# Another order of the same instructions on all five queues of a gated cross-attention and FFN block

## What was changed

The lists of SyncE, GpSimd, ScalarE, VectorE and TensorE for the opening, the slot and the ending are put in another order. Each call does what it did; a wait written ahead of a call on TensorE's list moves with it. The diff changes about 500 lines of lists; below are the slots of SyncE, GpSimd, ScalarE, VectorE and TensorE, in this order, and a stretch of TensorE's ending. The opening and the rest of the ending are reordered in the same manner, the spare matmuls of TensorE's opening among them.

```diff
--- before.py
+++ after.py
...
                 def slot(b):
                     spread_k_lo(b + 1, 2)
                     spread_k_lo(b + 1, 3)
                     store_x1(b - 2)
                     spread_k_hi(b + 1, 3)
+                    store_xq(b - 3)
+                    spread_q_hi(b + 2, 0)
                     move_weights(b + 1)
                     load_residual(b - 1)
+                    spread_q_lo(b + 2, 0)
+                    spread_q_hi(b + 2, 1)
+                    spread_k_hi(b + 2, 0)
+                    spread_k_hi(b + 2, 1)
+                    spread_k_hi(b + 2, 2)
+                    spread_q_lo(b + 2, 1)
+                    spread_q_hi(b + 2, 2)
+                    spread_k_lo(b + 2, 0)
+                    spread_q_lo(b + 2, 2)
+                    spread_q_lo(b + 2, 3)
+                    load_rows(b + 4)
+                    spread_q_hi(b + 2, 3)
                     load_context(b + 3)
-                    spread_q_hi(b + 2, 0)
-                    spread_q_lo(b + 2, 0)
-                    spread_q_lo(b + 2, 1)
-                    spread_k_hi(b + 2, 0)
-                    spread_k_lo(b + 2, 0)
-                    store_xq(b - 3)
-                    spread_q_lo(b + 2, 2)
-                    spread_q_hi(b + 2, 1)
-                    load_rows(b + 4)
+                    load_weights(b + 3)
                     spread_k_lo(b + 2, 1)
-                    spread_q_hi(b + 2, 2)
-                    spread_q_hi(b + 2, 3)
-                    spread_k_hi(b + 2, 1)
-                    spread_q_lo(b + 2, 3)
-                    spread_k_hi(b + 2, 2)
-                    load_weights(b + 3)
...
                 def slot(b):
                     select(b, 0)
+                    add_blocks(b, 0)
+                    rsqrt1(b + 3)
                     split_context(b + 2)
-                    add_blocks(b, 0)
                     select(b, 1)
                     add_blocks(b, 1)
-                    rsqrt1(b + 3)
                     select(b, 2)
                     add_blocks(b, 2)
                     select(b, 3)
                     add_blocks(b, 3)
                     low_k(b + 2, 0)
+                    low_k(b + 2, 1)
                     select(b, 4)
+                    low_t(b + 3, 0)
+                    quantise(b - 2, 0)
                     add_blocks(b, 4)
-                    low_k(b + 2, 1)
                     select(b, 5)
                     add_blocks(b, 5)
-                    low_t(b + 3, 0)
                     select(b, 6)
+                    add_blocks(b, 6)
+                    select(b, 7)
+                    add_blocks(b, 7)
                     low_t(b + 3, 1)
-                    select(b, 7)
-                    add_blocks(b, 6)
-                    add_blocks(b, 7)
-                    quantise(b - 2, 0)
                     quantise(b - 2, 1)
+                    weights(b + 2)
                     rsqrt2(b - 1)
-                    weights(b + 2)
...
                 def slot(b):
                     exps(b, 0)
                     copy_v(b + 1, 1)
                     norm2(b - 2, 0)
-                    norm2(b - 2, 1)
                     exps(b, 1)
                     high_q(b + 2, 0)
+                    norm2(b - 2, 1)
+                    norm1(b + 3, 0)
                     high_o(b - 1, 0)
                     high_q(b + 2, 1)
                     exps(b, 2)
-                    norm1(b + 3, 0)
                     exps(b, 3)
+                    norm1(b + 3, 1)
                     high_k(b + 2, 0)
-                    high_o(b - 1, 1)
                     copy_k(b + 2, 0)
+                    copy_u(b, 0)
                     exps(b, 4)
                     high_k(b + 2, 1)
                     copy_k(b + 2, 1)
-                    copy_u(b, 0)
-                    norm1(b + 3, 1)
+                    high_o(b - 1, 1)
                     high_t(b + 3, 0)
+                    copy_t(b + 3, 0)
                     exps(b, 5)
-                    copy_t(b + 3, 0)
+                    high_t(b + 3, 1)
+                    copy_t(b + 3, 1)
                     copy_u(b, 1)
                     exps(b, 6)
-                    high_t(b + 3, 1)
-                    copy_t(b + 3, 1)
                     exps(b, 7)
+                    copy_u(b, 2)
                     if b + 1 == B - 2:
                         copy_steps()
+                    weights(b + 2)
                     copy_rows(b + 1)
                     move_rows(b + 1)
                     if b + 1 == B - 2:
                         store_steps()
-                    copy_u(b, 2)
-                    weights(b + 2)
+                    copy_u(b, 3)
                     copy_v(b + 2, 0)
-                    copy_u(b, 3)
...
                 def slot(b):
+                    measure_x(b + 3)
                     normalise(b - 1, 0)
                     normalise(b - 1, 1)
-                    measure_x(b + 3)
                     maxima(b + 1, 0)
                     maxima(b + 1, 1)
                     split_q(b + 2, 0)
@@ -1356,12 +1376,17 @@
                     maxima(b + 1, 4)
                     maxima(b + 1, 5)
                     split_q(b + 2, 1)
-                    for h in range(6, 10):
-                        maxima(b + 1, h)
+                    maxima(b + 1, 6)
+                    maxima(b + 1, 7)
+                    maxima(b + 1, 8)
+                    maxima(b + 1, 9)
                     step(b - 2, 0)
                     maxima(b + 1, 10)
                     maxima(b + 1, 11)
                     low_o(b - 1, 1)
+                    if b + 2 == PIECES - 1:
+                        dve.tensor_scalar(w_scale[:, W1T:NW], w_scale[:, W1T:NW], gates[:, 1:2], None,
+                                          ALU.mult).then_inc(s["gate_step"], 1)
                     maxima(b + 1, 12)
                     maxima(b + 1, 13)
                     step(b - 2, 1)
@@ -1369,104 +1394,109 @@
                     maxima(b + 1, 15)
                     negate(b + 1)
                     weigh_rows(b + 2)
-                    if b + 2 == PIECES - 1:
-                        dve.tensor_scalar(w_scale[:, W1T:NW], w_scale[:, W1T:NW], gates[:, 1:2], None,
-                                          ALU.mult).then_inc(s["gate_step"], 1)
                     residual(b - 1, 0)
+                    measure(b - 1, 0)
                     residual(b - 1, 1)
-                    measure(b - 1, 0)
-                    measure(b - 1, 1)
                     reciprocals(b)
                     split_reciprocals(b)
+                    measure(b - 1, 1)
...
@@ -1856,30 +1886,30 @@
                     weigh(b, 0)
                     scores(b + 1, 6)
                     scores(b + 1, 7)
+                    keys(b + 2, 1)
                     score_pair(b, 4)
-                    keys(b + 2, 1)
                     scores(b + 1, 8)
                     scores(b + 1, 9)
                     output(b - 1, 0, 0)
                     scores(b + 1, 10)
-                    transposed(b + 3, 0)
                     scores(b + 1, 11)
                     score_pair(b, 5)
+                    transposed(b + 3, 0)
                     weigh(b, 1)
                     scores(b + 1, 12)
                     scores(b + 1, 13)
-                    score_pair(b, 6)
                     transposed(b + 3, 1)
                     output(b - 1, 0, 1)
                     scores(b + 1, 14)
+                    score_pair(b, 6)
                     scores(b + 1, 15)
+                    output(b - 1, 1, 0)
                     score_pair(b, 7)
-                    output(b - 1, 1, 0)
                     maxima_rows(b + 1)
+                    weigh(b, 2)
                     output(b - 1, 1, 1)
-                    weigh(b, 2)
+                    weigh(b, 3)
                     queries(b + 3, 0)
-                    weigh(b, 3)
                     values(b + 2, 0)
                     queries(b + 3, 1)
 
...
-                    output(B - 3, 1, 0)
                     weigh(B - 2, 3)
                     output(B - 3, 1, 1)
                     pe.wait_ge(s["u_copied"], GROUPS * (B - 2) + 4)
                     gate_up(0, 0, 0, 4)
+                    score_pair(B - 1, 0)
                     pe.wait_ge(s["mt_copied"], B - 1 + 1)
                     gate_up(0, 0, 1, 0)
                     pe.wait_ge(s["x1_done"], 2 * (B - 3) + 2)
                     gate_up(0, 1, 0, 6)
-                    score_pair(B - 1, 0)
                     pe.wait_ge(s["max_done"], 2 * NHEAD * (B - 1) + 32)
                     broadcast(B - 2, 0)
+                    score_pair(B - 1, 1)
                     pe.wait_ge(s["x1_done"], 2 * (B - 3) + 1)
                     gate_up(0, 1, 1, 7)
+                    pe.wait_ge(f["a_done"], 1)
+                    gate_up(0, 2, 0, 4)
                     pe.wait_ge(f["c_done"], 1)
                     broadcast(B - 2, 1)
-                    score_pair(B - 1, 1)
```

(94 more changed lines are left out.)

419 lines of the change are left out of this document (208 added, 211 removed).

## The program it belongs to

```python
# x 16 x 256 x 512, ctx 16 x 256 x 128, 16 heads of 32, inner width 1408; all float32
x = x + tanh(g_xattn) * xattn(layernorm(x), ctx, Wq, Wkv, Wout)
x = x + tanh(g_ffn) * ffn(layernorm(x), w_gate_up, w_down)

def xattn(q, latent_kv, Wq, Wkv, Wout):
    qp = q @ Wq.T
    k, v = split(latent_kv @ Wkv.T, 2, axis=-1)           # heads of 32
    scores = einsum('bhqd,bhkd->bhqk', qh, kh) / sqrt(32)
    scores = where(causal, scores, finfo.min)
    out = einsum('bhqk,bhkd->bhqd', softmax(scores), vh)
    return merge_heads(out) @ Wout.T

def ffn(x, w_gate_up, w_down):                            # 8-bit steps per row, kept as float
    gate, up = split(quant(x) @ quant(w_gate_up).T)
    return quant(silu(gate) * up) @ quant(w_down).T
```

## Where the time went without the edit

| | before |
|---|---|
| median of 3 runs, us | 739.97 |
| the runs, us | 746.11, 739.97, 739.68 |
| span of the profiled execution, us | 739.9 |
| time of the profiled execution by the same clock as the runs | not given; the span stands for it |
| TensorE busy, us (share) | 712.1 (96%) |
| VectorE | 608.2 (82%) |
| ScalarE | 418.9 (57%) |
| GpSimd | 572.4 (77%) |
| DMA packets, MB, mean rate | 137983, 137.59 MB, 186 GB/s |

### Profiler output for the unedited kernel

One profiled execution on the slowest core, in us unless ns is written; L12 is line 12 of the kernel. 1 busy time (PEld: TensorE's weight loads), 2 busy tenths in 40 slices (PEclk: granted clock), 3 DMA queues, 4 the chain that ended last, 5 costly groups with the idle time before them and its releaser, 6 DMA issues. The chain is left out here.

```text
span 739.9 us, 17134 instructions
## 1 busy us (share of the span) xinstructions
PE 712.1 (96%) x5401; PEld 513.4 (69%) x5401; DVE 608.2 (82%) x1900; ACT 418.9 (57%) x658; POOL 572.4 (77%) x763
## 2 busy tenths in 40 slices
PE   4989999999999999999999998999999999999996
PEld 3877888879888888888888786665444444444442
DVE  5576878888888787787788877779999999999994
ACT  5456658668577567576586575265453443443431
POOL 6438768787787787787787876469889888888884
PEclk9999999999999999999999999999999999999999
DMA  8895977876877877778778659954466665655657
GB/s 254 199 247 144 248 165 220 225 192 202 223 199 203 225 203 209 202 216 220 170 223 243 164 154 212 276 139 114 87 157 147 155 157 129 157 133 144 155 122 207
DMA packets 137983, 137.59 MB, mean 186 GB/s; under 512 B 90381, under 2 KB 99879, under 8 KB 137767
## 3 DMA queue, kind: packets, MB, share of 16 engines
q1 hardware_dynamic: 136832, 135.97, 71.8%
q10 hardware_dynamic: 1063, 0.54, 0.4%
HBM read 40.24 MB, written 25.31 MB: 89 GB/s over the span
## 5 line engine op out<-in xcount | busy, mean ns | idle before, releaser
L1229 DVE CUSTOM_DVE_ANT_0 junk<-psum,mask 128x128 f32<-128x128 f32 (+1 forms) x512 | 152.3, 353 | 42.3 <-PE psum L1598 41.5
L2050 PE MATMUL psum<-w1q,xqb 128*128 128x512 bf16 (+1 forms) x768 | 158.8, 362 | 0.0
L615 POOL TENSOR_SCALAR_AFFINE_SELECT prob<-prob 128x512 f32<-128x512 f32 x128 | 85.7, 670 | 68.5 <-ACT prob L924 67.3
L924 ACT ACTIVATE prob<-psum 128x768 f32<-128x768 f32 x128 | 103.7, 810 | 59.0 <-PE psum L1691 57.1
L798 POOL TENSOR_TENSOR hidden<-hidden 128x512 f32<-128x512 f32 (+1 forms) x94 | 111.0, 1197 | 29.2 <-ACT hidden L1141 29.2
L2050 PEld LDWEIGHTS psum<-w1q,xqb 128*128 128x128 bf16 x768 | 74.0, 98 | 79.9 <-issue 1.9
L1146 ACT ACTIVATE hidden<-hidden,round_bias,hinv 128x1408 f32<-128x1408 f32 x31 | 48.4, 1561 | 103.4 <-DVE hinv L1516 103.4
L623 POOL TENSOR_TENSOR prob<-prob 128x256 f32<-128x256 f32 x128 | 94.5, 745 | 6.2
L2060 PE MATMUL psum<-w2q,hqT 128*128 128x512 bf16 x341 | 78.7, 379 | 0.0
L1645 PE MATMUL psum<-xT_hi,wq_hi 128*128 128x256 f32 x256 | 75.3, 294 | 0.5 <-POOL xT_lo L630 0.5
L1598 PE MATMUL psum<-heads 96*128 96x256 f32 x256 | 75.0, 334 | 0.0
(11 more groups left out here) (131 smaller groups left out, 1796.2 us busy)
## 6 DMA issues: line engine op xcount, KB each, us to landing
heads<-k_hi SPq DMA_DIRECT2D x128, 128.0 KB, 4.0
heads<-q_hi SPq DMA_DIRECT2D x128, 128.0 KB, 4.0
xln<-x_dram SPq DMA_DIRECT2D x16, 512.0 KB, 4.7
heads<-k_lo SPq DMA_DIRECT2D x64, 128.0 KB, 4.2
heads<-q_lo SPq DMA_DIRECT2D x64, 128.0 KB, 3.0
x<-x_dram SPq DMA_DIRECT2D x16, 512.0 KB, 4.4
x_scratch<-x SPq DMA_DIRECT2D x16, 512.0 KB, 4.9
x1b<-x_scratch SPq DMA_DIRECT2D x32, 256.0 KB, 3.4
```

The source lines that it names most:

```text
L615: pool.affine_select(out=blk, in_=blk, compare_op=ALU.is_ge, fill=0.0, base=0, pattern=[[0, 4], [1, P]], channel_multiplier=-1).then_inc(s ...
L924: act.activation(prob[:, g % 2, pair % 2, 0:CAUSAL // P].rearrange("p k h q -> p h k q"), psum[:, 2:4, 0:CAUSAL].rearrange("p h (k q) -> p ...
L1229: dve.tensor_tensor_reduce(junk[:, n % 2, 0:w], psum[:, h % 2, cols], m, 1.0, LOWEST, ALU.add, ALU.max, mx[:, X % 2, t, h:h + 1]).then_inc ...
L2050: last = pe.matmul(psum[:, bank, 0:w], xqb[:, t % 4, k, :], w1q[:, k, half * I + o:half * I + o + w], start=(k == 0), stop=(k == KH - 1))
```

## Measured

The edit cost 1.9% of the run time.

The changed kernel takes 756.86 us (median of 4 runs, 752.24 to 757.62), the kernel before 740.0 us beside it. The ratio is 1.0191, 95% interval 1.014 to 1.0241: slower by about 1.9%.

What follows compares the result with a forecast made beforehand. The prediction took TensorE to bound the kernel, full in the slots. From 740 us it took off 3 for idle time won outside the slots and added 6 for late maxima's rows in 12 slots: 743 us, range 734 to 755.

Steps and rivals of the forecast that it cites:

- there is nothing to win in the slots: In the slots: TensorE is busy 40.00 us of 40 at full clock, and the change takes no work from it.
- the opening and the passage to the FFN would give 2 to 4 us: Opening and around the last slots: a better order wins TensorE idle time, 4.7 us of it between 40 and 80 us.
- the rows of maxima are issued 3 us later in each slot and land late, for 6 us in all: Slot: second transfer lands about 255.1, wanted at 253.94; 1.1 us taken whole, about half counted, 0.5 us in 12 slots.
- GpSimd's chain of selects and adds may add a little: Slot: the chain ahead of the earlier weighings is closer to TensorE's demand; no size given.
- The sum, 740 - 3 + 6 = 743 us: Whole kernel: 740 us before, 3 won from idle time, 6 lost in 12 slots; no change beyond 1%, chance 0.55.
- The other side: Slots: maxima's rows land at their median in every slot, 12 x 1.1 = 13 us, 753 us; slower by over 1%: 0.36.
- the 3 us that the forecast counts as won: Opening and around the last slots: the gain from TensorE's idle time, expected at 2 to 4 us, entered as 3.

## Afterwards

### Why the prediction had the direction right and the costs wrong

The kernel became slower by 1.9% (740.0 to 756.86 us). The main cause is the new order in the ending, where the last batch's attention and the first FFN tiles are mixed: TensorE there waits for late rows of maxima and for ScalarE, and runs at half clock behind the waits. With a few calls moved back there, and nothing else, the kernel took 745.24 us, 1.0046 times the time of before in place of 1.0191, so about three quarters of the loss is the ending's (the two intervals leave it anywhere from about a half upwards). The rest is in the slots, mostly 0.35 us in each. In what follows the copy of the negated maxima's rows on ScalarE, once per batch, serves as the ruler.

- That there is nothing to win in the slots, where TensorE was always busy: right. It was busy 40.00 of 40 us there and is busy 39.59 after.
- That the opening and the passage to the FFN would give 2 to 4 us: this is the step that failed, by the largest amount. The stretch was looked at only as idle time that could be won. The opening won nothing that shows: the row copy of batch 2, in the first slot, stands at 103.25 us where it stood at 102.83. And from the row copy of batch 13 to the end the kernel takes 332.0 us where it took 321.0. TensorE waited 4.59 us (0.78 before) for the last batch's rows of maxima, which were issued at 475.82 us: 4.3 us behind a transposed weight load that had stood behind them, and for a score pair that now came ahead of two gate-up groups. And it waited 0.65, 1.43 and 1.78 us for ScalarE, which now alternated exp and silu at 1.28 us for each table load. After the first wait, and again after the last two, the granted clock was at 1.2 GHz for 6.8 us, worth 3.4 us each time. With the waits of before taken off (0.78 us, and one of 1.33 that is gone), these terms add up to 13 us, and to 15 with 1.7 us of half clock from 460.3 us on, more than the 11 us of the tail; how they overlap was not parted. Moving the weight load alone cut the wait to 2.73 us; moving the silus alone removed four table loads, and a wait of 2.76 us for GpSimd's last add came in place of those for ScalarE. With both moved the stretch took 323.9 us in its one profile and the kernel 1.0105 times the time of before; with GpSimd's first product, the copy of u and the score pair moved too, 323.3 and 319.9 us in two profiles, and the kernel 1.0046 times.
- That the rows of maxima are issued 3 us later in each slot and land late, for 6 us in all: the order of events was right: the copy was foreseen to end at about 249.8 us and ended at 249.0, and the score pair came at 253.29. The cost in the slots was priced at 6 us and was about 1. The median landing over all batches was 3.2 us where the prediction took the 4.7 of the kernel before, so between 120 and 440 us one slot of eleven lost time at that pair, 0.76 us, and that pair started 0.09 us behind the landing of the rows. The mechanism is real and close. With a VectorE step moved so that the copy came 5.1 us behind the transposition in place of 3.4, the pair started 0.09 us behind the landing in ten of eleven slots and was 5.6 us late in two of them together, slots of 32.4 and 33.5 us appeared, and the kernel took 1.0343 times the time of before. With the wait for the negations (next item) taken away, six slots of ten were set by the landing, at 28.87 to 29.45 us where the others took 28.66 or 28.67. And the largest wait of the changed kernel, 4.59 us, is one for late rows, but in the ending, where the prediction did not look.
- That GpSimd's chain of selects and adds may add a little: GpSimd did cost time, but not by that chain, whose adds were 1 us early. It was busy at the moment in which VectorE negated the maxima. The two negations took 0.65 and 0.56 us in place of 0.18 and 0.19, TensorE waited 0.2 us for them, and the slot's period rose by 0.35 us: 3.9 of the 5.0 us lost by the row copy of batch 13, eleven slots on. In the kernel before, the one slot whose second negation was slow (0.60 us) shows the same wait, 0.21 us, and the same period, 29.07. With one GpSimd call moved the second negation was back at 0.19 us, TensorE's wait for it was gone and the period fell to 28.79 us. That the slow negations are due to GpSimd rests on the order of the starts: in both kernels a negation is slow where a GpSimd instruction began ahead of it, ends 0.03 to 0.05 us behind that instruction, and is fast where GpSimd began behind it. No run took GpSimd's work away. And the period's fall did not show in the time of a kernel with both repairs (744.51 beside 745.24 us), since there the late rows take its place.
- The sum, 740 - 3 + 6 = 743 us, was 14 us too low, and the measured median lies 1.9 us above the range's upper end of 755. That it came out on the slower side is in part luck: with the 6 us at the 1 us measured, the same sum would have said 2 us faster. The other side was named (753 us), by a mechanism that turned out to give 1 us in the slots, and its sum leaves out the 3 us that the forecast counts as won.
- What the clock adds varies from run to run. Of the four runs of the changed kernel three had mean clocks of 0.985 to 0.992 and took 756.19 to 757.62 us; the fourth had 0.998 and took 752.24. At 0.998 the whole run lost some 1.5 us to the clock, so about 12 us of the loss do not need the half clock; no trace shows where that run lost them.

### What to carry to other kernels

When a reordering leaves the bound engine's steady state full, price its borders: follow the last item of each chain through the fill and the drain, and see what now stands ahead of it on its own queue, a table load and a long DMA included. A stall of a few microseconds on TensorE can be paid twice, once as idle time and once as matmuls at half clock behind it, which the busy share counts as work; here 4.59 us of waiting were followed by 3.4 us lost to the clock, and 3.00 us of waiting in another kernel by none. And orders of several queues are tuned to each other: a call put back on one queue alone moves the wait to the next queue, so put back the whole group that feeds one wait.

### What the runs showed of the hardware

- A VectorE instruction of 0.18 us took 0.65 us when a GpSimd instruction had begun ahead of it, and ended 0.03 to 0.05 us behind that instruction. It was a 128 x 32 operation: what it waits is set by GpSimd's instruction, not by its own size. Where GpSimd began 0.01 to 0.08 us behind the VectorE instruction, this one took its 0.19 us.
- How long the lower clock lasts does not follow from the wait alone. At the last batch's first score pair it was at 1.2 GHz from 484.3 to 491.1 us behind a wait of 4.59 us, from 482.2 to 489.1 us around one of 2.85 us, from 483.5 to 487.0 us behind one of 2.73 us and from 481.0 to 484.5 us behind waits of 0.92 and 0.61 us. In a slot of the kernel with the VectorE step moved it did not fall behind a wait of 3.00 us.
- Two 16 KB transfers, which landed in 3.2 us (median), took up to 8.4 us in the ending beside the step table's 1664 KB and a transposed weight load, and up to 7.7 us at the same place in the kernel before, where the weight load was issued behind them.
